# An attention and channel-mix kernel on eight cores: an earlier first load, folds in every subtile, later weights in twelve pieces, and another order in the first and the last tile

## The chip, the cores and the metric

One Trainium2 chip, all 8 cores. The batch has 8 sequences and each core computes one of them alone, with no exchange between cores. The metric is device microseconds of the slowest core, and the number given for a kernel is the median of its runs.

## The reference, cut to what matters

For each sequence x of 8192 rows and 1024 columns:

```
h   = layernorm(x)
q,k,v = h@Wq+bq, h@Wk+bk, h@Wv+bv          (16 heads of 64)
qp  = relu(q@rw)+1e-6 ; kp = relu(k@rw)+1e-6        (rw per head)
kv  = sum over all rows of kp^T v ; ks = sum over all rows of kp
att = (qp@kv) / (qp.ks + 1e-6) ; a = att@Wo + bo
x2  = x + layernorm(a)
h2  = layernorm(x2) ; hp = h2 shifted down by one row
xr  = mu_r*h2 + (1-mu_r)*hp ; xk likewise with mu_k
f   = sigmoid(xr@Wr^T) * (square(relu(xk@Wk^T)) @ Wv^T)
out = x2 + layernorm(f)
```

Since kv and ks are sums over all rows, a first pass over all 8192 rows has to end before any output can be computed.

## The kernel before, in words

**Preparation.** The host hands over x and its transpose xt, both float32. The weights Wk, Wv, Wq and Wo (`wkT`, `wvT`, `wqT`, `wo`) come in 32 row chunks, n = 0 to 31, through a float32 staging tile (`RST`, seen as `stg`). ScalarE sums each chunk (`w_sum`), VectorE takes the mean out (`centre`, semaphore `cen`), and TensorE multiplies a chunk of Wk or Wq by the per-head matrix rw, or transposes a chunk of Wv (`fold`), whose result goes back through PSUM (`fold_out`).

**First pass.** 64 subtiles of 128 rows. Subtile u has on TensorE `k_a(u)` (16 matmuls of 128x512), `v_a(u-3)` (16 of them) and `kv_a(u-4)` (8 small ones). VectorE evicts K (`k_out`) and clamps it (`k_max`), ScalarE evicts V and squares x for the layernorm, GpSimd adds up the sum of kp (`k_add`). `k_a` reads the transposed x in tiles of 512 rows (4 subtiles) that rotate over three buffers `XT[0..2]`. GpSimd asks for these (`xt_load`, two halves that convert float32 to bf16), so they go through the software queue q0; x itself, in 128-row pieces, and the weight chunks are asked for by SyncE (`x_load`, `w_load`) and go through the hardware queue q1. `xt_load(j+3)` is issued in GpSimd's turn of subtile 4j+6 once V of subtile 4j+3 is done, and is read from subtile 4j+12 on. Folds of Wq (n 16 to 23) stand in every second subtile from u = 10, Wo's centring (n 24 to 31) in every second one from u = 28. The three weights of the second half are loaded by GpSimd, 2 MB of bf16 each: Wr at u = 44, Wk at 47 and Wv at 50.

**Between the passes.** `S`, `C`, the sums' block-diagonal forms, the product of kv with Wo (`m_chunk`), and the first tile's Q (`q0`, `n0`), which reads `h1T`, the transposed x scaled by 1/std (`h1_scale`, four GpSimd multiplications).

**Second pass.** 16 tiles i of 512 rows, each of 4 subtiles. The order on TensorE is written out by hand: `o_b` (4 subtiles of att@Wo), then `v_b(i-1,s)` (the last product of the tile before) and `h_b(i,s)` (8 transposes of h2 into one PSUM bank) by turns, `q_b(i+1,c)` (8 chunks), `k_b(i,c)` and `n_b(i+1,c)` by turns, `r_b` (4 subtiles). `h_b(i,s)` waits until ScalarE has copied the transposes of s-1 out of that bank (`h_out`, semaphore `he`). `k_b(i,0)` waits for all eight chunks of xk. On VectorE a tile is `y_out`, `x2_of`, `h2_of` for four subtiles with `f_of(i-1,s)` between them, `d_of` (difference with the row before), `xk_of` x8, `xr_of` x8, then `kr_of`, `ks_of`, `q_norm` for each chunk. In tile 0 no `v_b` stands between the `h_b`, since there is no tile before it; in tile 15 there is no `q_b`, since there is none after it:

```
for s in range(NSUB):
    if i > 0:
        v_b(i - 1, s)
    h_b(i, s)
if i + 1 < NT:
    for c in range(NCH):
        q_b(i + 1, c)
```

The first transposed tile is asked for behind a wait for the fourth chunk of Wk:

```
g.wait_ge(sem["wst3"], 16)
xt_load(0, XT[0], "xt0")
```

Of the kernel before, what the change touches and what calls it, by code (L numbers as in the profile page):

```python
# [38 lines left out]
    "ph", "he", "dd", "xk", "xr", "hcol", "hzero",  # L39
# [5 lines left out]
def build_program(S, NT):  # L45
# [36 lines left out]
    with ExitStack() as ctx:  # L82
# [75 lines left out]
        hi = RW1[:, 0:1024]  # L158
        lo = RW1[:, 1024:2048]
        ksumB = f32(RW1[:, 2048:4096])  # L160
        bvk = f32(RW1[:, 4096:6144])
        kvTbd = RW1[:, 6144:7168].rearrange("p (c f) -> p c f", c=NCH)
# [49 lines left out]
        def tensor(pe):  # L212
# [79 lines left out]
            for u in range(LAG + 1, NU):  # L292
# [3 lines left out]
                if 10 <= u < 26 and u % 2 == 0:  # L296
                    fold(16 + (u - 10) // 2)
# [36 lines left out]
            def q_chunk(i, c, b):  # L334
# [4 lines left out]
                for kd in range(NCH):  # L339
                    ins = pe.matmul(bank(b), WQ[:, kd, c * 128:(c + 1) * 128],  # L340
                                    h1T[:, kd, :],
                                    start=(kd == 0), stop=(kd == NCH - 1))
# [69 lines left out]
            def v_b(i, s):  # L412
                pe.wait_ge(sem["ks"], 8 * (i + 1))
                if i == 0 and s == 0:
                    pe.wait_ge(sem["wvl"], 16)
# [38 lines left out]
            def k_b(i, c):  # L454
                if c == 0:
                    pe.wait_ge(sem["xk"], 8 * (i + 1))
                    if i == 0:
                        pe.wait_ge(sem["wfl"], 16)
# [25 lines left out]
            def r_b(i, s):  # L484
                if s == 0:
                    pe.wait_ge(sem["xr"], 8 * (i + 1))
                    if i == 0:
                        pe.wait_ge(sem["wrl"], 16)
# [30 lines left out]
        def vector(v):  # L519
# [88 lines left out]
            for u in range(LAG + 1, NU):  # L608
# [9 lines left out]
                if 8 <= u < 24 and u % 2 == 0:  # L618
                    centre(16 + (u - 8) // 2)
                if 28 <= u < 44 and u % 2 == 0:  # L620
                    centre(24 + (u - 28) // 2)
# [19 lines left out]
            v.wait_ge(sem["Sev"], 1)  # L641
            v.tensor_tensor(
# [119 lines left out]

            def xr_of(i, c):
# [18 lines left out]
            for i in range(NT):  # L782
# [9 lines left out]
                if i > 0:  # L792
                    f_of(i - 1, 0)
                x2_of(i, 3)
                h2_of(i, 2)
                if i > 0:
                    f_of(i - 1, 1)
                d_of(i, 0)
                h2_of(i, 3)
                if i > 0:  # L800
                    f_of(i - 1, 2)
                d_of(i, 1)
                if i > 0:
                    f_of(i - 1, 3)
                d_of(i, 2)
                d_of(i, 3)
                for c in range(NCH):
                    xk_of(i, c)
# [25 lines left out]
        def scalar(sc):  # L834
# [64 lines left out]
            for u in range(LAG + 1, NU):  # L899
                x_sq(u + 4)  # L900
                if 8 <= u < 24 and u % 2 == 0:
                    w_sum(16 + (u - 8) // 2)
                if 28 <= u < 44 and u % 2 == 0:
                    w_sum(24 + (u - 28) // 2)
                v_out(u - LAG)
                if 10 <= u < 26 and u % 2 == 0:
                    fold_out(16 + (u - 10) // 2, WQ)
# [113 lines left out]
            for i in range(NT):  # L1021
# [9 lines left out]
                if i > 0:  # L1031
                    sq_f(i - 1, 0)
                h_out(i, 1)
                if i > 0:
                    sq_f(i - 1, 1)
                h_out(i, 2)
                h_out(i, 3)
                if i + 1 < NT:
                    for c in range(NCH):
                        q_out(i + 1, c, 4 + c % 3)  # L1040
                        if i > 0 and c in (1, 3):
                            sq_f(i - 1, 2 + c // 2)
                elif i > 0:
                    sq_f(i - 1, 2)
                    sq_f(i - 1, 3)
# [21 lines left out]
        def gpsimd(g):  # L1067
# [21 lines left out]
            g.wait_ge(sem["wst3"], 16)  # L1089
# [16 lines left out]
            def h1_scale(i):  # L1106

                def part(k):
                    if k == 0:
                        g.wait_ge(sem["xt1"], 32 * (6 + i))  # L1110
                        g.wait_ge(sem["rBl"], 16 * (i + 1))
                    sl = slice(2 * k, 2 * k + 2)
                    g.tensor_tensor(h1T[:, sl, :], h1T[:, sl, :],  # L1113
# [5 lines left out]
            for u in range(NU):  # L1119
# [182 lines left out]
```

## Time and profile before

| what | value |
|---|---|
| median of 3 runs | 1773.46 us (1772.09 to 1778.17) |
| the profiled execution, its time | 1779.66 us |
| its span, slowest core (core 2) | 1778.1 us |
| spans of the 8 cores | 1764.0 to 1778.1 us |
| TensorE busy | 1668.3 us, 94% of the span |
| VectorE, ScalarE, GpSimd busy | 1023.3, 995.6, 334.5 us |

The span runs from the first to the last instruction of a core; the execution's own time is 1.6 us above the slowest span. Rows are of core 2 where no other core is named. In a timeline row the columns are start, duration (both us), engine, line, operation, output and inputs, shapes, count, and in brackets how long the engine had been idle before it and what ended that. A busy TensorE can still be slow, when its granted clock is low; the windows view has that clock as a share of full speed.

### The profile page before, as it was taken

To read this page: it belongs to the slowest core of one execution; us is meant where nothing else is said; L and a number is where in the kernel's file an instruction comes from. 1 tells how busy PE (TensorE), PEld (TensorE's weight loads), DVE (VectorE), ACT (ScalarE), POOL (GpSimd) and SP (SyncE) were. 2 spreads that over 40 slices of the span, in tenths; PEclk is the share of its full clock that TensorE was granted. 3 is DMA by queue.
4 is the path that set the end of the run, shared out by engine and by line. 5 is a ranking of instruction groups with operands and counts; after the bars stand their busy time and mean duration, and the time that the engine had idled before them with its cause. 6 is when DMAs were issued, how large, how long until landed. Compare 5 with 4: busy or idle time off the path is not lost.

```text
span 1778.1 us, 26332 instructions; the slowest of 8 cores (1764.0 to 1778.1 us)
## 1 busy us (share of the span) xinstructions
PE 1668.3 (94%) x8404; PEld 792.0 (45%) x8572; DVE 1023.3 (58%) x1423; ACT 995.6 (56%) x1684; POOL 334.5 (19%) x211
## 2 busy tenths in 40 slices
PE   2899999997998789999999999999999999999976
PEld 1444544443444344444444444444444444444433
DVE  4644434442325657567675676756767567675673
ACT  4444433332224557667676576766767657676663
POOL 1333333333342020120101201012010120101000
PEclk9999999998999899999999999999999999999998
DMA  9778587679831101240312403124131241312202
GB/s 264 191 209 124 122 164 130 125 72 191 164 48 31 30 7 25 101 124 8 118 25 101 125 14 111 27 99 125 18 108 30 96 125 15 111 28 92 95 1 95
DMA packets 80295, 164.04 MB, mean 92 GB/s; under 512 B 13344, under 2 KB 46112, under 8 KB 80160
## 3 DMA queue, kind: packets, MB, share of 16 engines
q1 hardware_dynamic: 43104, 121.97, 20.8%
q0 software_dynamic: 37056, 40.37, 18.2%
q8 instruction: 72, 1.18, 0.3%
q14 instruction: 63, 0.52, 0.1%
HBM read 168.58 MB, written 33.59 MB: 114 GB/s over the span
## 4 chain that ended last, share of the span: by engine, by line
PE 75%; ACT 13%; DMA 5%; issue 4%; DVE 2%; ACTq 0%; DVEq 0%; SPq 0%; POOL 0%; POOLq 0%
PE PS L236 46%; PE PS L340 12%; PE PS L471 12%; DMA RT<-xt 4%; ACT junk L971 4%; ACT junk L957 3%; ACT RT L988 2%; PE PS L347 1%; PE PS L267 1%; ACT RYF L999 1%; DVE RYF L696 1%; ACT rs L976 1%; PE PS L434 1%; ACT rs L961 1%; DMA RST<-wkT 1%
## 5 line engine op out<-in xcount | busy, mean ns | idle before, releaser
L236 PE MATMUL PS<-RW,RT 128*128 128x512 bf16 x996 | 231.6, 383 | 36.1 <-DMA RT<-xt 32.3
L471 PE MATMUL PS<-RV,RST 128*128 128x512 bf16 x1004 | 240.5, 381 | 9.2 <-DVE RV L758 8.2
L564 DVE SCALAR_TENSOR_TENSOR RYF<-PS,rstd,RKB 128x1024 bf16<-128x1024 f32 x64 | 82.2, 1284 | 282.3 <-PE PS L236 275.1
L236 PE MATMUL PS<-RV,RT 128*128 128x512 bf16 x1000 | 231.2, 381 | 3.3 <-DVE RV L538 2.1
L881 ACT ACTIVATE RYF<-PS,rstd 128x1024 bf16<-128x1024 f32 x64 | 71.2, 1113 | 289.2 <-PE PS L236 276.9
L236 PE MATMUL PS<-RST,RV 128*128 128x512 bf16 x1005 | 230.0, 388 | 1.1
L236 PE MATMUL PS<-RWC,RW 128*128 128x512 bf16 x997 | 228.6, 379 | 1.4
L236 PE MATMUL PS<-RWO,RT 128*128 128x512 bf16 x1001 | 224.3, 382 | 5.2 <-DVE RT L671 3.9
L340 PE MATMUL PS<-RT,RWQ 128*128 128x512 bf16 x1001 | 224.8, 381 | 1.2
L696 DVE TENSOR_TENSOR RYF<-PS,boB 128x1024 f32<-128x1024 f32 x64 | 78.4, 1224 | 225.0 <-PE PS L236 225.0
L1103 POOL TENSOR_TENSOR RKA<-RKA,RYF 128x1024 f32<-128x1024 f32 x64 | 142.3, 2223 | 301.9 <-DVE RYF L572 283.5
L1113 POOL TENSOR_TENSOR RT<-RT,rB 128x1024 bf16<-128x1024 bf16 x64 | 135.9, 2147 | 294.5 <-DVE RYF L749 271.0
L1084 POOL DMA_DIRECT2D RT<-xt x64 | 49.5, 777 | 671.0 <-PE PS L340 625.3
L236 PEld LDWEIGHTS PS<-RW,RT 128*128 128x128 bf16 x1024 | 98.2, 99 | 143.9 <-issue 40.8
L471 PEld LDWEIGHTS PS<-RV,RST 128*128 128x128 bf16 x1024 | 100.4, 98 | 130.2 <-issue 10.9
L236 PEld LDWEIGHTS PS<-RST,RV 128*128 128x128 bf16 x1024 | 101.9, 100 | 126.5 <-issue 24.1
L236 PEld LDWEIGHTS PS<-RWO,RT 128*128 128x128 bf16 x1024 | 100.7, 98 | 126.7 <-issue 7.5
L236 PEld LDWEIGHTS PS<-RV,RT 128*128 128x128 bf16 x1024 | 100.3, 98 | 123.0 <-issue 6.8
L340 PEld LDWEIGHTS PS<-RT,RWQ 128*128 128x128 bf16 x1024 | 99.8, 98 | 117.9 <-issue 2.2
L1058 ACT ACTIVATE RW<-PS 128x1024 bf16<-128x1024 f32 x64 | 65.5, 1023 | 152.6 <-PE PS L236 152.6
L236 PEld LDWEIGHTS PS<-RWC,RW 128*128 128x128 bf16 x1024 | 98.4, 98 | 110.1
L774 DVE TENSOR_SCALAR RW<-PS 128x512 bf16<-128x512 f32 x128 | 88.4, 691 | 86.2 <-PE PS L471 83.5
(111 smaller groups left out, 2012.4 us busy)
## 6 DMA issues: line engine op xcount, KB each, us to landing
RX<-x SPq DMA_DIRECT2D x128, 512.0 KB, 8.2
RT<-xt POOLq DMA_DIRECT2D x64, 512.0 KB, 11.1
out<-RYF SPq DMA_DIRECT2D x64, 512.0 KB, 5.9
RST<-wkT SPq DMA_DIRECT2D x8, 512.0 KB, 10.3
RST<-wvT SPq DMA_DIRECT2D x8, 512.0 KB, 27.9
RST<-wqT SPq DMA_DIRECT2D x8, 512.0 KB, 23.9
RST<-wo SPq DMA_DIRECT2D x8, 512.0 KB, 10.3
rB<-rsd SPq DMA_DIRECT2D x16, 256.0 KB, 3.2
```

The costliest lines, as they stand in the source:

```text
L236: ins = pe.matmul(p[:, half * 512:(half + 1) * 512], lhs(kd), rhs(kd, half), start=(kd == 0), stop=(kd == NCH - 1))
L340: ins = pe.matmul(bank(b), WQ[:, kd, c * 128:(c + 1) * 128], h1T[:, kd, :], start=(kd == 0), stop=(kd == NCH - 1))
L471: ins = pe.matmul(bank(b), WF[:, kd, c * 128:(c + 1) * 128], xk[:, kd, :], start=(kd == 0), stop=(kd == NCH - 1))
L564: v.scalar_tensor_tensor(KP[:, u % KPR, :], pair(pair_no("K", u)), rstd[:, u:u + 1], bkB[:, :], OP.mult, OP.add).then_inc(sem["kst"], 1)
L696: v.tensor_tensor(YF[:, s % 2, :], pair(s % 2), boB[:, :], OP.add).then_inc(sem["ye"], 1)
L774: v.tensor_scalar(kact[:, c, :], bank(4 + (2 * c + 2) % 3), 0.0, None, OP.max).then_inc(sem["kr"], 1)
L881: sc.activation(VV[:, u % VR, :], pair(pair_no("V", u)), AF.Copy, scale=rstd[:, u:u + 1]).then_inc(sem["vev"], 1)
L957: sc.activation(junk[:, 0, :], YF[:, s % 2, :], AF.Square, accum_out=ssy[:, n:n + 1]).then_inc(sem["sqy"], 1)
L971: sc.activation(junk[:, 0, :], xslot(n), AF.Square, bias=negm[:, n:n + 1], accum_out=ssx[:, n:n + 1]).then_inc(sem["sqx"], 1)
L1058: sc.activation(rr[:, s, :], pair(s % 2), AF.Sigmoid).then_inc(sem["sg"], 1)
L1103: g.tensor_tensor(kac, kac, KP[:, u % KPR, :], OP.add).then_inc(sem["kacc"], 1)
L1113: g.tensor_tensor(h1T[:, sl, :], h1T[:, sl, :], rB[:, :].unsqueeze(1).broadcast_to([128, 2, TT]), OP.mult).then_inc(sem["h1s"], 1)
```

## The change

- GpSimd issues `xt_load(0)` without waiting for a chunk of Wk.
- Wq is folded in each subtile from u = 10 to 17, and Wo is loaded, summed and centred in each subtile from u = 18 to 25 (its loads stand in SyncE's order at u = 12 to 19).
- The three later weights are loaded in twelve pieces of 512 KB (bf16), one every third subtile from u = 18 to 51, Wv first, then Wr, then Wk.
- The scaled xt of tile 1 has a buffer of its own, `h1T1`, in the lower half of `RW1`, loaded once all K are done; the load for tile 2 goes into `h1T` as soon as the first tile's Q is done. Small operands of the junction move to other regions. `h1_scale(1)` waits for tile 0's last `q_norm`; `h1_scale(2)` has no load ahead of it any more and follows Q of tile 1 at once.
- Tile 0: TensorE's order is Q of tile 1, with the four `h_b` behind its chunks 1 to 4; ScalarE's evictions of Q are put between its other work to match.
- Tile 15: TensorE's order is V0 H0 V1 H1 H2 H3 V2 V3; ScalarE does all `h_out` ahead of the `sq_f`.
- Tiles 0 and 15: xk is computed in halves of 256 rows (`xk_half`), the first half before the last two `d_of`; in tile 15 the last two `f_of` stand between xk and xr.

```diff
@@ tensor, PLAN
-        if 10 <= u < 26 and u % 2 == 0:
-            PLAN.append(("F", 16 + (u - 10) // 2))
+        if 10 <= u < 18:
+            PLAN.append(("F", 6 + u))
@@ tensor, second pass
-                for s in range(NSUB):
-                    if i > 0:
+                if i == 0:
+                    for c in range(NCH):
+                        q_b(1, c)
+                        if 1 <= c < 5:
+                            h_b(0, c - 1)
+                elif i + 1 < NT:
+                    for s in range(NSUB):
                         v_b(i - 1, s)
-                    h_b(i, s)
-                if i + 1 < NT:
+                        h_b(i, s)
                     for c in range(NCH):
                         q_b(i + 1, c)
+                else:
+                    v_b(i - 1, 0)
+                    h_b(i, 0)
+                    v_b(i - 1, 1)
+                    for s in range(1, NSUB):
+                        h_b(i, s)
+                    v_b(i - 1, 2)
+                    v_b(i - 1, 3)
@@ vector
+            def xk_half(i, c, half):
+                sl = slice(256 * half, 256 * half + 256)
+                v.wait_ge(sem["dd"], 4 * i + 2 * half + 2)
+                if c == 0 and half == 0 and i > 0:
+                    v.wait_ge(sem["pkf"], 8 * i)
+                ins = v.scalar_tensor_tensor(xk[:, c, sl], xr[:, c, sl],
+                                             mukc[:, c:c + 1], h2T[:, c, sl],
+                                             OP.mult, OP.add)
+                ins.then_inc(sem["xk" if half else "xk0"], 1)
...
+                else:
+                    x2_of(i, 3)
+                    h2_of(i, 2)
+                    if i > 0:
+                        f_of(i - 1, 0)
+                    d_of(i, 0)
+                    h2_of(i, 3)
+                    if i > 0:
+                        f_of(i - 1, 1)
+                    d_of(i, 1)
+                    for c in range(NCH):
+                        xk_half(i, c, 0)
+                    d_of(i, 2)
+                    d_of(i, 3)
                 for c in range(NCH):
-                    xk_of(i, c)
+                    if 0 < i < NT - 1:
+                        xk_of(i, c)
+                    else:
+                        xk_half(i, c, 1)
+                if i == NT - 1:
+                    f_of(i - 1, 2)
+                    f_of(i - 1, 3)
@@ scalar, second pass
+                if i == 0:
+                    q_out(1, 0, 4)
                 rstd_x2(i, 2)
+                if i == 0:
+                    q_out(1, 1, 5)
                 h_out(i, 0)
                 rstd_x2(i, 3)
-                if i > 0:
+                if i == 0:
+                    for s in range(1, NSUB):
+                        q_out(1, s + 1, 4 + (s + 1) % 3)
+                        h_out(0, s)
+                    for c in range(5, NCH):
+                        q_out(1, c, 4 + c % 3)
@@ gpsimd
-            g.wait_ge(sem["wst3"], 16)
             xt_load(0, XT[0], "xt0")
...
-                if u == 44:
-                    g.wait_ge(sem["cen"], 32)
-                    g.dma_start(WR, w_h["wr"].rearrange(
-                        "(c p) e -> p c e", p=128)).then_inc(sem["wrl"], 16)
...
+                if 18 <= u < 54 and u % 3 == 0:
+                    n = (u - 18) // 3
+                    if n == 0:
+                        g.wait_ge(sem["fold"], 24)
+                    if n == 4:
+                        g.wait_ge(sem["cen"], 32)
+                    nm, dst, sm = (("wvf", WV, "wvl"), ("wr", WR, "wrl"),
+                                   ("wkf", WF, "wfl"))[n // 4]
+                    cs = slice(2 * (n % 4), 2 * (n % 4) + 2)
+                    g.dma_start(dst[:, cs, :], w_h[nm].rearrange(
+                        "(c p) e -> p c e", p=128)[:, cs, :]
+                        ).then_inc(sem[sm], 16)
...
             g.wait_ge(sem["pk"], NU)
+            xt_load(1, h1T1, "xt0")
+            g.wait_ge(sem["kst"], NU)
...
             g.wait_ge(sem["pq"], 8)
-            xt_load(1, h1T, "xt1")
+            xt_load(2, h1T, "xt1")
+            g.wait_ge(sem["qn"], 8)
             for k in range(4):
                 h1_scale(1)(k)
@@ sync
-                if 24 <= u < 32:
-                    w_load(24 + u - 24)
+                if 12 <= u < 20:
+                    w_load(12 + u)
```

## Rows read from the trace of the kernel before

**Rows 1.** The page: its span, and TensorE's busy time.
```profile
span 1778.1 us, 26332 instructions; the slowest of 8 cores (1764.0 to 1778.1 us)
...
PE 1668.3 (94%) x8404; PEld 792.0 (45%) x8572; DVE 1023.3 (58%) x1423; ACT 995.6 (56%) x1684; POOL 334.5 (19%) x211
```

**Rows 2.** Waits of TensorE: waiting line, releaser, total us, times, longest; core 2.
```profile
PE PS L236 <- DMA RT<-xt: 32.3, 3, 20.9
```

**Rows 3.** The same wait on core 6, the shortest core.
```profile
PE PS L236 <- DMA RT<-xt: 25.7, 2, 21.2
```

**Rows 4.** Timeline of GpSimd and TensorE, start of the kernel.
```profile
13.89 1.67 POOL L1084 DMA_DIRECT2D RT<-xt  x2 [10.45 <-DMA RST<-wkT]
...
23.30 1.06 PE L283 MATMUL PS<-RRW,RYF 128*128 128x128 bf16 x8
45.21 5.13 PE L236 MATMUL PS<-RW,RT 128*128 128x512 bf16 x15 [20.86 <-DMA RT<-xt]
...
72.27 3.62 PE L236 MATMUL PS<-RW,RT 128*128 128x512 bf16 x16
```

**Rows 5.** The chain that ended last, start of the kernel: start us, us, what.
```profile
14.82 29.67 DMA RT<-xt
```

**Rows 6.** Software queue from 25 to 60 us: packets, MB, share of 16 engines.
```profile
q0 software_dynamic: 1340, 1.33, 33.8%
```

**Rows 7.** Windows: stretch, length, busy by engine, TensorE clock, DMA share, GB/s.
```profile
60.00:76.00 16.00, 13.22 (x85) 6.97 (x85) 12.60 (x17) 8.44 (x13) 9.36 (x6) 1.00 0.42 84
...
110.00:380.00 270.00, 268.47 (x1496) 133.36 (x1523) 111.20 (x161) 109.53 (x166) 97.78 (x56) 1.00 0.69 129
...
438.00:448.00 10.00, 6.14 (x23) 2.52 (x24) 0.85 (x1) 0.00 (x0) 0.00 (x0) 0.67 1.09 183
```

**Rows 8.** Chain that ended last, around 400 us.
```profile
395.73 45.99 DMA RT<-xt
```

**Rows 9.** Timeline of TensorE at the end of that stretch.
```profile
441.86 4.98 PE L236 MATMUL PS<-RW,RT 128*128 128x512 bf16 x16 [9.53 <-DMA RT<-xt]
```

**Rows 10.** Software queue from 380 to 480 us, as in Rows 6.
```profile
q0 software_dynamic: 6708, 9.85, 78.1%
```

**Rows 11.** DMA issues from 110 to 380 us: count, KB each, median us to landing.
```profile
RT<-xt POOLq DMA_DIRECT2D x18, 512.0 KB, 18.2
```

**Rows 12.** Timeline of TensorE in tile 0.
```profile
569.78 16.22 PE L236 MATMUL PS<-RWO,RT 128*128 128x512 bf16 x62 [3.95 <-DVE RT L671]
...
598.18 15.71 PE L340 MATMUL PS<-RT,RWQ 128*128 128x512 bf16 x63
613.72 1.89 PE L471 MATMUL PS<-RV,RST 128*128 128x512 bf16 x7
...
634.01 13.97 PE L236 MATMUL PS<-RST,RV 128*128 128x512 bf16 x63
```

**Rows 13.** Timeline of ScalarE in tile 0: h_out and q_out.
```profile
591.21 1.01 ACT L988 ACTIVATE RT<-PS 128x1024 bf16<-128x1024 bf16 x1
...
601.95 0.69 ACT L930 ACTIVATE RT<-PS,bqF 128x512 bf16<-128x512 f32 x1 [2.44 <-PE PS L340]
```

**Rows 14.** Timeline of VectorE and GpSimd in tile 0.
```profile
600.42 5.39 DVE L758 SCALAR_TENSOR_TENSOR RV<-RV,colsb,RT 128x512 bf16<-128x512 bf16 x8
605.73 5.38 DVE L765 SCALAR_TENSOR_TENSOR RV<-RV,colsb,RT 128x512 bf16<-128x512 bf16 x8
...
622.98 9.30 POOL L1113 TENSOR_TENSOR RT<-RT,rB 128x1024 bf16<-128x1024 bf16 x4 [6.99 <-DMA RT<-xt]
```

**Rows 15.** VectorE's lines of q_norm and ks_of, whole span: duration ns min/median/max.
```profile
L671 DVE SCALAR_TENSOR_TENSOR RT<-RT,RKA x128: 677/684/2622, 553.5 to 1670.2; 128x512 bf16<-128x512 bf16 x128
...
L779 DVE TENSOR_TENSOR RW<-RW x128: 407/415/1755, 618.6 to 1737.8; 128x512 bf16<-128x512 bf16 x128
```

**Rows 16.** Timeline of TensorE, tile 15: last transposes, K, R.
```profile
1712.19 0.61 PE L434 MATMUL PS<-idn,RKB 128*128 128x128 bf16 x8
1720.98 15.78 PE L471 MATMUL PS<-RV,RST 128*128 128x512 bf16 x63 [8.18 <-DVE RV L758]
1736.59 13.98 PE L236 MATMUL PS<-RST,RV 128*128 128x512 bf16 x62
```

**Rows 17.** Timeline of VectorE in tile 15: f_of.
```profile
1712.60 1.22 DVE L727 SCALAR_TENSOR_TENSOR RYF<-PS,RW 128x1024 f32<-128x1024 f32 x1 [3.15 <-PE PS L236]
```

More of the change, by code:

```diff
@@ L156, in build_program @@
         rwf = f32(RYF[:, 5120:6144]).rearrange("p (c f) -> p c f", c=NCH)
[L158 to L162, printed above, removed]
+        hi = RW1[:, 4096:5120]
+        lo = RW1[:, 5120:6144]
+        ksumB = f32(RW1[:, 6144:8192])
+        bvk = f32(RKA)
+        kvTbd = RKB[:, 0:1024].rearrange("p (c f) -> p c f", c=NCH)
+        h1T1 = RW1[:, 0:4096].rearrange("p (c t) -> p c t", c=NCH)
         ksbd = rwbd
@@ L295, in tensor @@
                 kv_a(u - LAG - 1)
-                if 10 <= u < 26 and u % 2 == 0:
-                    fold(16 + (u - 10) // 2)
+                if 10 <= u < 18:
+                    fold(6 + u)
                 if u == 26:
@@ L617, in vector @@
                     x_neg(n)
[L618 to L621, printed above, removed]
+                if 8 <= u < 16:
+                    centre(8 + u)
+                if 18 <= u < 26:
+                    centre(6 + u)
                 if u == 27:
@@ L900, in scalar @@
                 x_sq(u + 4)
[L901 to L904, printed above, removed]
+                if 8 <= u < 16:
+                    w_sum(8 + u)
+                if 18 <= u < 26:
+                    w_sum(6 + u)
                 v_out(u - LAG)
-                if 10 <= u < 26 and u % 2 == 0:
-                    fold_out(16 + (u - 10) // 2, WQ)
+                if 10 <= u < 18:
+                    fold_out(6 + u, WQ)
                 if u == 46:
@@ L1027, in scalar @@
                 rstd_y(i, 3)
+                if i == 0:
+                    q_out(1, 0, 4)
                 rstd_x2(i, 2)
+                if i == 0:
+                    q_out(1, 1, 5)
                 h_out(i, 0)
                 rstd_x2(i, 3)
-                if i > 0:
+                if i == 0:
[4 more added lines that the diff above has]
+                        q_out(1, c, 4 + c % 3)
+                elif i + 1 < NT:
                     sq_f(i - 1, 0)
-                h_out(i, 1)
-                if i > 0:
+                    h_out(i, 1)
                     sq_f(i - 1, 1)
-                h_out(i, 2)
-                h_out(i, 3)
-                if i + 1 < NT:
+                    h_out(i, 2)
+                    h_out(i, 3)
                     for c in range(NCH):
                         q_out(i + 1, c, 4 + c % 3)
-                        if i > 0 and c in (1, 3):
+                        if c in (1, 3):
                             sq_f(i - 1, 2 + c // 2)
-                elif i > 0:
-                    sq_f(i - 1, 2)
-                    sq_f(i - 1, 3)
+                else:
+                    for s in range(1, NSUB):
+                        h_out(i, s)
+                    for s in range(NSUB):
+                        sq_f(i - 1, s)
                 if i > 0:
@@ L1106, in h1_scale @@
             def h1_scale(i):
+                buf = h1T1 if i == 1 else h1T
                 def part(k):
                     if k == 0:
[L1110 removed]
+                        if i == 1:
+                            g.wait_ge(sem["xt0"], 32 * 7)
+                        else:
+                            g.wait_ge(sem["xt1"], 32 * (6 + i - (i > 1)))
                         g.wait_ge(sem["rBl"], 16 * (i + 1))
                     sl = slice(2 * k, 2 * k + 2)
[L1113 removed]
+                    g.tensor_tensor(buf[:, sl, :], buf[:, sl, :],
                                     rB[:, :].unsqueeze(1).broadcast_to(
```

38 lines of the change are left out of this document (15 added, 23 removed), and 1 row of the table SEMS.

## The prediction

> **What bounds the kernel now.** I read the page first: TensorE is busy for 94% of the span [rows 1], so only its idle or slow stretches can be won. The waits of TensorE come next, and then, for each long wait, the timeline and the chain around it. The reader is to see four places.
>
> Start: the folds of Wk end at 24.4 us, then TensorE idles 20.9 us until the first transposed tile lands [rows 4]. That load was issued at 13.9 us and took 29.7 us [rows 5], in DMA engines that are busy throughout.
>
> Middle: the wait for xt has 11.4 us besides the one at the start, 32.3 less 20.9 [rows 2]; on core 6 it is 4.5, 25.7 less 21.2 [rows 3]. One xt load took 46 us [rows 8], against a median of 18.2 in the stretch before [rows 11], because three 2 MB weight loads share its queue. TensorE then idles 9.5 us [rows 9] and comes back at a granted clock of 0.67, between the levels of 1.2 and 2.4 GHz, for that window [rows 7]; its next K takes 4.98 us [rows 9] against 3.62 [rows 4], and the V behind it is slow in part. I put 2.5 us on that, so the place costs 14 us on core 2 and about 6 on core 6.
>
> Tile 0: the output product ends at 586.0 and Q begins at 598.2 [rows 12]. Between them stand only four transposes, each behind a chain of VectorE and ScalarE. K begins at 613.7 and R at 634.0 [rows 12].
>
> Tile 15: the last transposes are at 1712.2, K waits 8.2 us for xk and starts at 1721.0, and 15.8 us later comes R [rows 16], of which K takes some 1.9 more than R's 13.98 for as many matmuls.
>
> **The change, part by part.** *First load.* Its issue moves from 13.9 to about 3.5 us, 10.4 earlier. It now shares the engines with all of Wk. The software queue had a third of their time [rows 6], so with the same share the load again takes 29.7 us and lands near 34. Wk slips: its transfer, some 15 us within the 24.4 to the end of the folds, runs at two thirds of its rate, so the folds end by 32 and stay under the load. K(0) starts near 34.5 instead of 45.2. Does this last? K(4), at 72.3 [rows 4], needs all of Wv, 8 pieces of x and the second transposed tile. From 60 to 76 us the DMA share is only 0.42 [rows 7], so 9.3 us of engine time lie free and the same bytes can be there that much earlier; x and Wv follow in the same queue. From 110 us TensorE is busy 268.5 of 270 us [rows 7], so a gain here goes to the end undiminished. I take 9.5 us; bounds 4 (the saturated queues give half back) and 15 (the load, against an emptier queue, lands at the end of the folds).
>
> *Folds and Wo in each subtile* add no work. A subtile takes 7.36 us (32 matmuls of 0.216, which is 13.8 us over 64, and 0.45 for the small ones). ScalarE and VectorE were each busy about 110 of 270 us [rows 7], 3 us in a subtile, with a fold or a centring in some; at twice that, 6 us, they would still fit. Hidden, 0. If a weight chunk came late, TensorE has the next K or V and the small matmuls, about 4 us, before the PSUM pair is wanted, and past that it is paid one to one: a loss of 4 as the other bound.
>
> *Twelve pieces.* In 380 to 480 us q0 used 78.1 us of engine time for 9.85 MB in 6708 packets [rows 10], of which about 3072 are the three weights. At 160 ns for an xt packet (141 from 25 to 60 us, 0.338x35x16/1340, [rows 6], somewhat more here) the other 3636 take 36 us, which leaves about 42 us for the weights, 3.5 for a piece. Over the 243 us of u = 18 to 51 that is 0.17 on a share of 0.69 [rows 7]: 0.86 at most. A piece ahead of an xt load adds 3.5 to 6 us to its 18.2 [rows 11]. How long may it take? In the stall, 46.0 less the 9.5 idle [rows 8, 9] is 36.5 us. 24 is well below, so the stall goes without a new one: 14 us on core 2, 6 on core 6. GpSimd issues twelve times instead of three, under 1 us each, in idle time. Bounds: 14 saved, or 4 where two of the pieces still meet a late xt.
>
> *Tile 0.* After 586.0 TensorE has Q(0), Q(1) at once (8 matmuls of 0.216, 1.73 each), H0 at 589.5, Q(2). ScalarE now has two `q_out` of 0.69 ahead of the first `h_out` [rows 13], which moves it from 591.2 to about 592.5; its end frees the bank for H1 at 593.6, and by the same chain (a `q_out` and an `h_out`, 1.7, and the last rstd, 1.8) H2 comes at 597, H3 at 599.3, and Q(7) ends at 605. On VectorE the first half of xk hides before that; the last `d_of` is at 602 and eight halves at 0.40 (half of 5.39/8 and some fixed cost, [rows 14]) end at 605.5. K starts near 605.6, 8.1 earlier. But VectorE still has eight xr (5.4 us) and the K chunks rotate over banks that `kr_of` must free. And GpSimd's `h1_scale(2)`, no longer behind a load, now starts at 605, just over these xr. The four scales overlapped the kr, ks and q_norm before, for 9.3 us [rows 14], and four VectorE operations with two SBUF inputs were stretched, up to 2622 and 1755 ns from 684 and 415 [rows 15]: about 6 us in sum. xr has the form of L671. So xr ends near 617.5 instead of 611, the second `n_b` goes at 619 where it went at 617.4, and from there no scale disturbs: 6 chunks at 1.94 give R at 630.5, and about 1 us more for a low clock after the wait. Gain 2.5 us; bounds 9 (no stretching of xr) and -2 (clock lost longer).
>
> The Trainium skill says in "SBUF — State Buffer", section "Who interferes with whom", that a VectorE instruction with two SBUF inputs contends with a GpSimd instruction that reads SBUF, and that one of them then blocks for the whole of the other. The stretched rows agree as far as they go, but no row here has xr under a scale. By the rule tile 0 gives 2.5; if only q_norm and ks_of were hit, it would give about 8.5 and the sum would be 6 us larger.
>
> *Tile 15.* H2 and H3 wait only for the bank and the rstd, not for V2, V3, so H3 falls near 1707.6 instead of 1712.2. V2 and V3 (6.9 us) then fill TensorE to 1714.5, while VectorE does first halves, two d and second halves, to 1714.8. K starts at 1715.0, 6 us earlier, at full clock. Then two `f_of` of 1.2 [rows 17] and xr of 5.4 [rows 14] stand before the first kr: 1722.6, while TensorE can do three chunks (5.2 us) without one. It waits about 3.3 us and the other chunks follow: R at 1732.3 instead of 1736.6. Gain 4.5 with rounding for the clock; bounds 1 and 8. What follows R, the last `f_of` and the last stores, is unchanged.
>
> The other fourteen tiles keep their order.
>
> **The sum.** 9.5 + 14 + 2.5 + 4.5 = 30.5 us off the profiled execution, 1779.7: 1749. That execution is 6.2 above the median, 1773.5, and the spread of its cores is largely the middle stall. A core with the small stall gains 6 + 16.5 = 22.5 from 1764: 1741.5. The slowest core should lie between the two, so with a little off for the stall being smaller in the median run I say 1747, 1.5% below the median.
>
> **Rivals.**
> 1. The transposed loads are late elsewhere. For: DMA share 0.69 already [rows 7], more to come at u = 18 to 20 where Wo's last chunks and the first pieces coincide. Against: 24 us needed of 36.5. Price: the middle gain falls from 14 to about 4: 1757 to 1760. Chance 0.1.
> 2. The early first load is handed back: Wk and x come later by what xt takes, and K(4) or the folds of Wq wait. For: engines saturated from 4 to 60 us. Against: 9.3 us free after it. Price: 5 to 9 us less: 1752 to 1756. Chance 0.13.
> 3. xr is not stretched, and tile 15 gives its upper bound: 6 to 9 us more: 1738 to 1741. Chance 0.15.
> 4. Slower: one mechanism, twelve pieces that each push an xt load past its 36.5 us. It decides once a load takes twice its 18.2. Each late load costs its wait and about 2.5 us of low clock; eight tiles late by 2.5 us each cost 40 us, over the 30.5 won with the old stall counted: 1783. Chance 0.03.
> 5. It does not do what it says: the first load stays tied to the saturated queues, the middle stall returns in smaller form, and tiles 0 and 15 are held by VectorE in any order: within 0.3% of before. Chance 0.04.
>
> My forecast has 0.55, its own range 1742 to 1753. A measurement of this kernel tells about 0.3%, 5 us, from no change. The range of 1736 to 1761 takes in cases 1 to 3. Faster 0.93, within 0.3% 0.04, slower 0.03.
>
> **What would show it.** In the changed kernel's profile: K(0) at 33 to 36 us, K(4) near 62; no TensorE wait on xt of more than 1 us after the first; xt landings below 30 us from 170 to 410 us; Q of tile 1 directly behind the output product, K of tile 0 8 us earlier relative to it, then a wait of some 8 us at the second `n_b` with xr durations near 2 us under L1113; in tile 15 a K wait under 1 us and a wait of 3 us at its fourth chunk. The prediction is wrong above all if K(4) has not moved by about as much as K(0), or if xt is late again.

## The result, and the profile after

The changed kernel takes 1754.40 us, the median of 4 runs (1753.86 to 1758.12); the kernel before, beside it, 1772.78 (1772.05 to 1778.17). The ratio is 0.9893, with a 95% interval of 0.9875 to 0.9911: 18.4 us by the medians, 1.1% by the ratio, faster. The forecast was 1747 with a range of 1736 to 1761, its own part of it 1742 to 1753. It was made against one profiled execution of 1779.7 us, from which it took 30.5; the profiled execution of the changed kernel takes 1758.12, which is 21.5 less. Its median core ends at 1748.7 us, and core 1, the slowest, at 1756.3.

In some executions four of the cores were granted a lower clock and took longer; medians and ratios leave these out, except that in four of the runs below (the first x pieces ahead, xr mixed, and the first of the two runs each with the scales behind the additions and with the last scale held) some of cores 4 to 7 stood at 0.98 or less in every execution, the kernel before included, so that these ratios are less sure than their intervals say.

The page: span and the busy time of TensorE, to be laid beside [rows 1]. The span is 21.8 us shorter, and 84 us of it TensorE is still idle.

```profile
span 1756.3 us, 26543 instructions; the slowest of 8 cores (1747.2 to 1756.3 us)
...
PE 1672.7 (95%) x8572; PEld 790.8 (45%) x8572; DVE 1024.4 (58%) x1439; ACT 995.8 (57%) x1684; POOL 345.0 (20%) x220
```

The waits of TensorE on core 1, the view of [rows 2] (waiting line, releaser, total us, times, longest):

```profile
PE PS L226 <- DVE RWC L544: 29.0, 10, 9.9
PE PS L435 <- ACT RT L1031: 14.5, 18, 1.9
PE PS L237 <- DMA RT<-xt: 6.0, 1, 6.0
PE PS L318 <- DVE RW L650: 4.7, 1, 4.7
PE PS L348 <- DVE RW L800: 4.0, 1, 4.0
PE PS L237 <- DVE RT L686: 4.0, 1, 4.0
PE PS L472 <- DVE RW L800: 2.7, 1, 2.7
```

The three waits on xt have become one, and 32.3 us of it have become 6.0. But the first row, folds that wait for a centred chunk of Wk or Wv, is 29.0 us long. In the kernel before, core 2, it was half of that:

```profile
PE PS L225 <- DVE RWC L531: 15.4, 8, 9.9
```

Two more waits have another place or size: 4.7 us at the column sums that close the first pass, where of the kernel before core 4 had 4.9 and core 2 none, and 4.0 us at the second `n_b` of tile 0, where before the last two `n_b` waited 1.6 and 2.7.

The start, TensorE on core 1 (start, duration, line, operation, count, idle before and its releaser), beside [rows 4]:

```profile
33.39 1.06 PE L284 MATMUL PS<-RRW,RYF 128*128 128x128 bf16 x8
40.47 6.08 PE L237 MATMUL PS<-RW,RT 128*128 128x512 bf16 x16 [6.01 <-DMA RT<-xt]
49.85 1.01 PE L226 MATMUL PS<-idn,RWC 128*128 128x128 bf16 x8 [3.31 <-DVE RWC L544]
...
52.29 5.29 PE L237 MATMUL PS<-RW,RT 128*128 128x512 bf16 x16 [0.18 <-DVE RYF L577]
...
74.21 3.62 PE L237 MATMUL PS<-RW,RT 128*128 128x512 bf16 x16
```

K(0) starts at 40.5 instead of 45.2, and K(4) at 74.2, where it was 72.3. On the eight cores K(0) is at 39.1 to 40.7 us (44.7 to 46.8 before) and K(4) at 72.3 to 74.6 (71.5 to 74.3 before). The first load brought nothing that reaches K(4).

Where it went can be followed. The chain that ended last had the load of xt here [rows 5]; now it has a piece of x, and behind it ScalarE, which squares the last piece of x and then sums the first chunk of Wv, for which the first fold of Wv waits (core 1; start, us, what, then ScalarE's timeline):

```profile
8.98 32.28 DMA RX<-x
```
```profile
45.76 1.15 ACT L904 ACTIVATE junk<-RX,negm 128x1024 bf16<-128x1024 f32 x1
...
47.63 1.06 ACT L885 ACTIVATE junk<-RST 128x1024 bf16<-128x1024 f32 x1
```

On all eight cores ScalarE comes to that sum without idle time, so Wv's chunk was there, and starts it at 46.0 to 47.7 us, where it was 37.8 to 39.3 before. The fold then waits, and TensorE's granted clock falls to 0.50, its lower level of 1.2 GHz, just when K(1) runs:

```profile
50.00:55.00 5.00, 4.58 (x23) 2.38 (x22) 3.97 (x5) 2.72 (x5) 1.94 (x2) 0.50 0.96 308
```

K(1) takes 4.6 to 5.7 us on the eight cores, and took 3.61 on all of them before. In the mean of the cores K(0) is 5.7 us earlier, the first fold of Wv 1.7 us earlier, and K(4) 0.5 us later.

The engines by windows on core 1, the view of [rows 7] (window, its length, then PE, PEld, DVE, ACT and POOL busy with their counts, granted clock, DMA share, GB/s):

```profile
4.00:60.00 56.00, 24.04 (x140) 13.96 (x141) 27.79 (x34) 25.28 (x41) 4.41 (x5) 0.94 1.00 279
60.00:76.00 16.00, 13.44 (x86) 6.97 (x85) 13.86 (x20) 8.46 (x14) 7.55 (x5) 1.00 0.36 72
110.00:380.00 270.00, 270.00 (x1527) 133.50 (x1525) 112.04 (x163) 108.89 (x165) 103.10 (x65) 1.00 0.79 147
380.00:480.00 100.00, 100.00 (x542) 48.47 (x541) 38.34 (x54) 33.33 (x50) 35.31 (x23) 1.00 0.79 134
```

The DMA engines are at a share of 1.00 from 4 to 60 us; then they have room, 0.36, as they had before, 0.42 [rows 7]. In the middle TensorE is busy without a gap from 110 to 480 us, at full clock. With the pieces the DMA share there is 0.79 instead of 0.69.

From K(4) to the end of the first pass (the column sums) six of the eight cores need 452.8 to 453.5 us, core 2 456.6 and core 1 457.7. Before it was 467.8 on core 2 and 459.1 on core 6, the two cores that the prediction costed, and 459.1 to 471.3 over all eight.

The end of the first pass, core 1: on GpSimd the load that tile 0 needs and the scaling that waits for it, then TensorE at the column sums and the product after them.

```profile
483.08 1.52 POOL L1137 DMA_DIRECT2D RT<-xt  x2
...
515.00 2.14 POOL L1170 TENSOR_TENSOR RT<-RT,rB 128x1024 bf16<-128x1024 bf16 x1 [17.15 <-DMA RT<-xt]
```
```profile
531.88 0.58 PE L318 MATMUL PS<-RW,ones 128*128 128x512 bf16 x1 [4.73 <-DVE RW L650]
```

That load took 32 us here; on core 3 it took some 17, and TensorE did not wait. The 4.7 us lie within the 457.7 of core 1, and the low clock after them makes the stretch from the column sums to the output product 32.0 us instead of 29.7.

Tile 0, TensorE on core 1, beside [rows 12]:

```profile
563.89 15.66 PE L237 MATMUL PS<-RWO,RT 128*128 128x512 bf16 x64 [3.95 <-DVE RT L686]
579.39 3.62 PE L341 MATMUL PS<-RW,RWQ 128*128 128x512 bf16 x16
...
599.37 1.89 PE L472 MATMUL PS<-RV,RST 128*128 128x512 bf16 x8 [0.99 <-ACT RT L973]
...
607.18 0.59 PE L348 MATMUL PS<-RT,RRW 128*128 128x512 bf16 x1 [3.98 <-DVE RW L800]
607.56 3.62 PE L472 MATMUL PS<-RV,RST 128*128 128x512 bf16 x8
...
621.46 13.98 PE L237 MATMUL PS<-RST,RV 128*128 128x512 bf16 x64
```

From the start of the output product to K it is 35.5 us (43.9 before), from K to R 22.1 (20.3), together 57.6 where core 2 needed 64.2 and core 6 65.4. All eight cores now need 57.1 to 58.0.

VectorE and GpSimd in that stretch, core 1, beside [rows 14]:

```profile
598.93 5.39 DVE L791 SCALAR_TENSOR_TENSOR RV<-RV,colsb,RT 128x512 bf16<-128x512 bf16 x8
604.42 1.93 DVE L856 COPY RT<-RT 128x8 bf16<-128x8 bf16 x1
606.25 1.27 DVE L800 TENSOR_SCALAR RW<-PS 128x512 bf16<-128x512 f32 x2
607.45 1.23 DVE L805 TENSOR_TENSOR RW<-RW 128x512 bf16<-128x512 bf16 x1
608.60 2.62 DVE L686 SCALAR_TENSOR_TENSOR RT<-RT,RKA 128x512 bf16<-128x512 bf16 x1
611.90 1.61 DVE L805 TENSOR_TENSOR RW<-RW 128x512 bf16<-128x512 bf16 x1
...
598.65 14.57 POOL L1170 TENSOR_TENSOR RT<-RT,rB 128x1024 bf16<-128x1024 bf16 x4 [26.32 <-PE PS L341]
```

The eight xr (L791) run under the four scales at 5.39 us, their old time. The scales take 14.57 us where they took 9.30 [rows 14], and most of the excess lies in one of them (duration ns min/median/max):

```profile
L1170 POOL TENSOR_TENSOR RT<-RT,rB x4: 2126/2454/7654, 598.6 to 610.6; 128x1024 bf16<-128x1024 bf16 x4
```

7.65 less 2.13 us is 5.5, about as long as the eight xr together.

Tile 15, TensorE on core 1, beside [rows 16]:

```profile
1688.45 8.19 PE L237 MATMUL PS<-RWC,RW 128*128 128x512 bf16 x32
1696.47 5.34 PE L472 MATMUL PS<-RV,RST 128*128 128x512 bf16 x24
1704.54 10.37 PE L472 MATMUL PS<-RV,RST 128*128 128x512 bf16 x40 [2.73 <-DVE RW L800]
1714.75 13.98 PE L237 MATMUL PS<-RST,RV 128*128 128x512 bf16 x64
```

From the output product to K it is 33.8 us, 5.0 less than before; from K to R 18.3, 2.3 to 2.7 more. After three chunks K waits 2.73 us, and its last five take 10.37 us, where forty matmuls at R's pace (64 in 13.98) take 8.7: the granted clock is 0.70 from 1704.5 to 1710 us.

### The profile page after: what moved, and what is told of

Its sections match the earlier page's. It is cut to its first block, busy times and chain, and to the rows that moved or that the text cites. A ratio compares the mean times of both kernels' runs of the same rounds, so it can differ in the third digit from the quotient of the medians.

```text
span 1756.3 us, 26543 instructions; the slowest of 8 cores (1747.2 to 1756.3 us)
## 1 busy us (share of the span) xinstructions
PE 1672.7 (95%) x8572; PEld 790.8 (45%) x8572; DVE 1024.4 (58%) x1439; ACT 995.8 (57%) x1684; POOL 345.0 (20%) x220
## 3 DMA queue, kind: packets, MB, share of 16 engines
q1 hardware_dynamic: 43104, 121.97, 21.4%
## 4 chain that ended last, share of the span: by engine, by line
PE 77%; ACT 13%; issue 4%; DVE 3%; DMA 2%; SPq 0%; ACTq 0%; DVEq 0%; POOL 0%; POOLq 0%
PE PS L237 48%; PE PS L472 12%; PE PS L341 12%; ACT junk L1014 4%; ACT junk L1000 3%; DMA RX<-x 2%; ACT RT L1031 2%; PE PS L348 2%; PE PS L268 2%; ACT RYF L1042 1%; DVE RYF L711 1%; ACT rs L1019 1%; PE PS L435 1%; ACT rs L1004 1%; DVE RV L791 1%
## 5 line engine op out<-in xcount | busy, mean ns | idle before, releaser
L472 PE MATMUL PS<-RV,RST 128*128 128x512 bf16 x1024 | 244.6, 383 | 3.7 <-DVE RW L800 2.7
L237 PE MATMUL PS<-RW,RT 128*128 128x512 bf16 x1024 | 235.6, 384 | 7.6 <-DMA RT<-xt 6.0
L237 PE MATMUL PS<-RST,RV 128*128 128x512 bf16 x1024 | 223.6, 379 | 0.0
L341 PE MATMUL PS<-RT,RWQ 128*128 128x512 bf16 x960 | 210.8, 379 | 0.0
L1137 POOL DMA_DIRECT2D RT<-xt x62 | 48.2, 779 | 635.5 <-PE PS L341 591.7
L341 PEld LDWEIGHTS PS<-RT,RWQ 128*128 128x128 bf16 x960 | 93.0, 98 | 109.4
```

Source lines behind the costliest of these rows:

```text
L237: ins = pe.matmul(p[:, half * 512:(half + 1) * 512], lhs(kd), rhs(kd, half), start=(kd == 0), stop=(kd == NCH - 1))
L341: ins = pe.matmul(bank(b), WQ[:, kd, c * 128:(c + 1) * 128], (h1T1 if i == 1 else h1T)[:, kd, :], start=(kd == 0), stop=(kd == NCH - 1))
L472: ins = pe.matmul(bank(b), WF[:, kd, c * 128:(c + 1) * 128], xk[:, kd, :], start=(kd == 0), stop=(kd == NCH - 1))
```

## The experiments

Each ratio is against the kernel before, run on the same chip.

**Was the early load worth anything?** First the changed kernel with the one wait put back:

```diff
+            g.wait_ge(sem["wst3"], 16)
             xt_load(0, XT[0], "xt0")
```

> The changed kernel with one edit undone: the first transposed load waits for the fourth chunk of Wk again. Theory 1 (bytes): the DMA engines are saturated from 4 to 64 us in either order, so what the early load wins at K(0), 5.8 us, is paid back at the first fold of Wv, since the x pieces behind it land about 11 us later. K(0) goes back to 45 to 46 us, the first fold of Wv stays at 49 to 51, K(4) at 72 to 74, and the time is 1754 within 2 us of the changed kernel. Theory 2 (the gain is carried): K(4) comes 5 to 6 us later than now and the time is 1760.

Measured: 1754.21 us, ratio 0.9893 (0.9874 to 0.9912), that of the whole change. K(0) is back at 44.7 to 46.6 us, K(4) stays at 72.2 to 74.6. Then the reverse, the kernel before with only that wait removed:

> The kernel before with only the wait ahead of the first transposed load taken out. Theory 1 (bytes): 1773 within 2 us, K(0) near 40 us, K(4) at 73 to 75. Theory 2 (carried): 1767.

Measured: 1773.7 us, ratio 1.0002 (0.9989 to 1.0016). K(0) at 39.2 to 40.8, K(4) at 71.8 to 75.2. The start of core 3 of this run:

```profile
40.29 5.35 PE L236 MATMUL PS<-RW,RT 128*128 128x512 bf16 x16 [3.91 <-DMA RT<-xt]
50.10 0.61 PE L225 MATMUL PS<-idn,RWC 128*128 128x128 bf16 x8 [4.46 <-DVE RWC L531]
```

The first fold of Wv is at 50.1 here, at 49.9 in the changed kernel, and at 50.2 on core 2 of the kernel before. So the early load is worth 5.8 us at K(0) and nothing at K(4), in either kernel: shown both ways.

**Why is it given back?** The idle time moves from K(0) to the folds of Wv. One idea was that only the sum of the bytes counts and the order in the queue is free; another that x itself is what is late. To tell them apart, the first x pieces were asked for ahead of Wk's last four chunks:

```diff
-            for n in range(8):
+            for n in range(4):
                 w_load(n)
...
-            for n in range(8, 16):
+            for n in range(4, 16):
                 w_load(n)
```

> The changed kernel with the first four pieces of x asked for ahead of the last four chunks of Wk. Theory 1 (bytes in sum): the first fold of Wv comes when the bytes before it have landed, whatever their order; K(0) may even be later, K(4) stays at 73 to 75 us and the time within 1.5 us of 1754. Theory 3 (x alone): K's first eviction and the sums of Wv stand behind x piece 3, which landed at 45 us; with it early K(4) comes 3 to 4 us earlier and the time falls to 1751.

Measured: ratio 0.9957 (0.9932 to 0.9983), less than half of the gain left. K(0) is at 44 to 47 us and K(4) at 79 to 82, 7 us later. On core 0:

```profile
46.09 5.05 PE L237 MATMUL PS<-RW,RT 128*128 128x512 bf16 x15 [0.90 <-ACT RW L892]
57.12 1.01 PE L226 MATMUL PS<-idn,RWC 128*128 128x128 bf16 x8 [5.98 <-DVE RWC L544]
```

Now Wk's last chunks hold K(0), and Wv's folds come 7 us later. The first idea falls: the order matters. The second is not settled, since with Wk late the order of the work hides what x is worth: VectorE has x's sums behind Wk's last folds, and the squares of x, for whose pieces nothing waited, start only at 49.0 us on core 0. The other suspect was SP, which may ask for a Wv chunk only when a staging buffer of Wk is centred. The first four chunks of Wv were therefore asked for without that wait, into parts of the x buffer that are free until then:

```diff
+        def wsrc(n):
+            return X[:, n - 4, :] if 8 <= n < 12 else stg[:, n % 8, :]
...
-                if n >= 8:
+                if n >= 12:
...
+            sy.wait_ge(sem["cen"], 12)
             for n in range(4, 8):
                 x_load(n)
```

The last lines hold back x pieces 4 to 7, whose places are taken until then.

> The changed kernel with the first four chunks of Wv staged in four idle slots of the x tile, so that their loads are asked for without waiting until chunks of Wk are centred; x pieces 4 to 7 wait for those four instead. It tells why the early first load gave nothing. Theory 1 (bytes): the engines are saturated whatever is asked for, Wk's last chunks, x 0 to 3 and Wv share them, and asking for Wv still earlier takes from Wk and x: K(4) stays at 73 to 75 us or comes later. Theory 4 (gate): Wv was late only because its loads were issued late, 12.7 to 36.6 us instead of 9.9 to 25; then the first fold of Wv comes near 45 and K(4) at 67 to 69, and the time falls by 5.

Measured: ratio 0.9901 (0.9879 to 0.9922), the same. The first Wv fold is at 48.3 to 49.8 on the eight cores (48.2 to 49.9 in the changed kernel), 0.5 us earlier in the mean, and K(4) at 72.0 to 74.2. The window from 40 to 50 us, core 1:

```profile
40.00:50.00 10.00, 5.05 (x23) 2.12 (x21) 4.61 (x10) 7.70 (x14) 1.72 (x2) 0.94 0.43 174
```

The DMA share is 0.40 to 0.47 there on all cores, against 0.96 to 1.00 in the changed kernel, and the fold comes no sooner. So it waited neither for Wv's bytes nor, from 40 us on, for free engines. What is left is x: the early transposed tile goes ahead of its first four pieces while the engines are full, VectorE's last wait for one of them ends at 39.8 to 41.4 us instead of 32.8 to 34.4, and ScalarE has the sums of Wv behind the squares of x. This is read from the traces of all cores. No run put the sums ahead of the squares, so what the early load would then be worth is open. How the engines divide themselves between loads that are outstanding in both queues was not measured.

**The parts.** The kernel before with only the folds and Wo in each subtile and the twelve pieces:

```diff
-                if 10 <= u < 26 and u % 2 == 0:
-                    fold(16 + (u - 10) // 2)
+                if 10 <= u < 18:
+                    fold(6 + u)
...
-                if u == 44:
...
+                if 18 <= u < 54 and u % 3 == 0:
```

> The kernel before with only the folds and Wo in each subtile and the twelve pieces. My theory: the wait for xt around 430 us goes, K(4) to the end of the first pass takes 453 us on every core instead of 459 to 473, and the time falls by 8 to 11 us, to 1762 to 1765, with the profile's slowest core at about 1765. Rival: most of the middle is paid by the junction, where the load for the first tile's Q lands late on some core, and the time falls by less than 5.

Measured: 1762.31 us, ratio 0.9938 (0.9920 to 0.9956), 11 us less. K(4) to the column sums is 452.8 to 455 us on all cores, and past the first load no core waits on xt for more than 1.5 us. And the changed kernel's tiles 0 and 15 and its loads at the end of the first pass, with the wait, the three large loads and the folds as before:

```diff
+            g.wait_ge(sem["wst3"], 16)
...
-                if 18 <= u < 54 and u % 3 == 0:
...
+                if u == 44:
+                    g.wait_ge(sem["cen"], 32)
+                    g.dma_start(WR, w_h["wr"].rearrange(
...
```

> The kernel before with only the buffer of its own for tile 1 and the new orders of tiles 0 and 15: no early first load, the three 2 MB loads and the folds as before. My theory: tile 0 gives 6.5 us and tile 15 2.5 us on each core wherever the middle stall lies, so 9 us, 1763 to 1765, and with the 8 to 11 of the weights alone this makes up the whole change without the first load. Rival: the parts overlap, and this one alone gives under 5.

Measured: 1765.1 us, ratio 0.9948 (0.9929 to 0.9967). The stall is back and differs from core to core, 1.7 to 18.4 us. On core 4, the slowest at 1770.6, the first load is 21.4 of this row and the stall 18.4:

```profile
PE PS L237 <- DMA RT<-xt: 39.8, 3, 21.4
```

0.9938 x 0.9948 x 1.0002 = 0.9888, against 0.9893 for the whole. The parts add up within their intervals of about 0.002 each way.

**The late load before tile 0.** On core 1 of the changed kernel, GpSimd stood at `h1_scale(0)` while the last `k_add`, and behind them the column sums, waited. The scales were put behind the last `k_add`:

```diff
-                if u >= NU - 4:
-                    h1_scale(0)(u - (NU - 4)) if u < NU - 1 else None
-            h1_scale(0)(3)
+            for k in range(4):
+                h1_scale(0)(k)
```

> The changed kernel with the four h1_scale(0) of GpSimd behind its last k_add instead of between the last ones. In the changed kernel's slowest core the xt load for the first tile landed 32 us after its issue, GpSimd stood on it, k_add(63) came late and TensorE waited 4.7 us for the column sums and lost clock: 7 us against the other cores. My theory: which core this meets varies, the time is set by it, and with the scales last the time falls by 2 to 5 us, to 1749 to 1752, and no core waits on line 650 any more. Rival: the slowest core is set by something else (late xt in the first pass), and the time stays within 1 us of 1754; or the scales, now later, hold up Q of the first tile and it rises.

Measured: ratio 0.9902 (0.9862 to 0.9941). The wait at the column sums is gone on all cores, but the interval is too wide for 2 to 5 us. The same kernel on another chip:

> The same kernel as the one with h1_scale(0) behind the last k_add alone, again, since that comparison was disturbed. My theory: 1750 to 1753, the wait on line 650 on no core. Rival: within 1 us of 1754, since a core that meets a late xt in the first pass (up to 5 us in the runs so far) sets the time just as often.

Measured: 1755.11 us, ratio 0.9897 (0.9882 to 0.9912), the same as the whole change. That gain did not come. The wait on L650 is gone, but the slowest core, core 0 at 1755.5, now waits 3.4 us for an xt tile in the first pass, besides the first load:

```profile
PE PS L237 <- DMA RT<-xt: 7.7, 2, 4.3
```

**Who pays in tile 0?** If the scales under xr cost the time, they should be held back until the first half of the chunks is through:

```diff
+                    else:
+                        g.wait_ge(sem["ks"], 8)
+                        g.wait_ge(sem["qn"], 16)
```

> The changed kernel with h1_scale(2) of GpSimd held until the last ks and q_norm of tile 0's K phase. In the changed kernel four scales took 14.6 us there and one copy, two ks and one q_norm of VectorE were stretched by 5.7 us together. My theory: without them TensorE's wait at the second n_b falls from 4.0 to about 2.2 us and the second and third n_b come earlier, R of tile 0 starts 3 to 4 us earlier after the output product (54 us instead of 57.6), and the time falls by 3 to 4. Rival: the wait is set by xr before kr, which was not stretched, and the gain is under 1.5.

No ratio came of it. Output product to R in tile 0 took 55.0 to 55.8 us on cores 0 to 3, and 53.4 on three of the others, where the changed kernel has 57.1 to 58.0. The same kernel on another chip:

> The same kernel as the one with h1_scale(2) held alone, again on a comparison that can be read. Output product to R of tile 0 was 55.3 us on undisturbed cores there, against 57.6. My theory now: 2.3 us on every core and a time of 1752. Rival: the 0.6 to 1.5 us that the spread of the cores hides leave nothing that can be told from 1754.

Measured: 1750.5 us, ratio 0.9873 (0.9856 to 0.9889). By the ratios that is 3.5 us under the changed kernel, though the two intervals overlap. Output product to R is 53.1 to 55.9 us, K to R 18.0 to 19.6. Core 7, VectorE and GpSimd:

```profile
592.56 5.38 DVE L791 SCALAR_TENSOR_TENSOR RV<-RV,colsb,RT 128x512 bf16<-128x512 bf16 x8
598.05 0.19 DVE L856 COPY RT<-RT 128x8 bf16<-128x8 bf16 x1
598.15 1.29 DVE L800 TENSOR_SCALAR RW<-PS 128x512 bf16<-128x512 f32 x2
599.36 0.41 DVE L805 TENSOR_TENSOR RW<-RW 128x512 bf16<-128x512 bf16 x1
599.69 0.69 DVE L686 SCALAR_TENSOR_TENSOR RT<-RT,RKA 128x512 bf16<-128x512 bf16 x1
...
614.21 8.41 POOL L1170 TENSOR_TENSOR RT<-RT,rB 128x1024 bf16<-128x1024 bf16 x4 [48.24 <-DVE RW L805]
```

Alone, the four scales take 8.41 us and no VectorE operation is stretched. xr takes 5.38 with scales or without. So the overlap costs the copy, the two `ks_of` and the `q_norm` 5.7 us together (1.93, 1.23, 1.61 and 2.62 against 0.19, 0.41, 0.41 and 0.69) and xr nothing.

**The xr in one piece.** What is left is that all eight xr stand ahead of the first `kr_of`. With the scale held as above, each xr was put directly ahead of its `kr_of`, in tiles 0 and 15:

```diff
-                    xr_of(i, c)
...
+                    if mixed:
+                        xr_of(i, c)
```

> The kernel with h1_scale(2) held, and besides in tiles 0 and 15 each xr chunk put directly ahead of its kr chunk instead of all eight xr ahead of the first kr. My theory: K(3) of tile 15 no longer waits 2.7 us behind xr and keeps its clock, K to R of tile 15 takes 14 us instead of 18.3; in tile 0 K to R takes 17 to 18 us, bound by VectorE's 2.2 us a chunk, instead of 22. Against the kernel with the scale held alone 3 to 5 us less, against the changed kernel 6 to 8: 1746 to 1748. Rival: VectorE is the bound in both tiles in either order and the mix gives under 1.5.

Measured: ratio 0.9868 (0.9825 to 0.9911), too wide to tell it from the scale held alone. The traces are clearer: output product to R in tile 0 is 52.9 to 53.7 us, K to R 17.6, and in tile 15 K to R is 14.3 instead of 18.3, on all cores.

**All of it,** the scales behind the additions, the last scale held, xr mixed:

> All three repairs on the changed kernel: h1_scale(0) behind the last k_add, h1_scale(2) held until tile 0's last q_norm, and xr mixed with kr in tiles 0 and 15. In the runs so far, on undisturbed cores, output product to R of tile 0 fell from 57.6 to 53.0 us and K to R of tile 15 from 18.3 to 14.3. My theory: 4.6 + 4.0 from these and 0 to 3 from the scales at the junction, so 1744 to 1747, about 8 to 10 below the changed kernel, ratio to the kernel before 0.983 to 0.986. Rival: the slowest core is set by a late xt in the first pass on some core, which eats up to 5 of it: 1750.

Measured: ratio 0.9836 (0.9819 to 0.9852), 1743.5 to 1745.6 us: the fastest version, some 10 us under the changed kernel. Core 6, the slowest at 1742.8, TensorE in tile 15:

```profile
1686.80 13.97 PE L472 MATMUL PS<-RV,RST 128*128 128x512 bf16 x63 [0.66 <-DVE RV L784]
1701.09 1.24 PE L237 MATMUL PS<-RST,RV 128*128 128x512 bf16 x5 [0.32 <-DVE RV L791]
```

K runs through without a gap.

## Why the prediction held, and where it did not

The time lies in the range, 7 us above the forecast of 1747 and 1.4 above its own part of the range. Of the four terms, one failed entirely, one was too large, one too small, and one held. That the range held is in part luck: the 9.5 us of the start are missing, and tile 0 gave back 4 to 6 of them for a reason that the forecast had the other way round.

**The start, 9.5 forecast, 0 measured: the step that failed.** K(0) came 5.8 us earlier, not 10.7, and K(4) not at all: rival 2, given back in full. Its time, 1752 to 1756, is where the result lies; it had a chance of 0.13. The failed step is the sentence that from 60 to 76 us "9.3 us of engine time lie free and the same bytes can be there that much earlier". A free stretch behind a saturated one does not say that the saturated one can hand over sooner. From 4 to 60 us the engines had nothing free in either kernel. The load itself, issued at 3.7 us, took some 36 us, where I had let it take its 29.7 again. Moved forward, it pushed the sum of Wk's last chunk from 19.8 to 30.4 us, and ScalarE's first square of x from 28.2 to 39.6. I had kept K(0) to K(4) at its 27 us; it became 33.7. The path that the forecast left out is the one to the first fold of Wv: four squares of x and rstd on ScalarE, and only then the sum of Wv's chunk. Before, that sum started at 37.8 to 39.3 us and the fold stood behind K(0) alone; now it starts 8 us later and the fold waits 3 to 5 us behind K(0). Of the two low clocks, the one of K(0), 6.08 us against 3.62, is hidden by this wait; the one of K(1), 5.29 against 3.61, is paid, and takes the 1.7 us by which the first fold of Wv had become earlier.

**The middle, 14 on core 2 and 6 on core 6: held.** K(4) to the column sums fell by 6.3 on core 6, and where it stays free of waits it is 452.8 us, 15.0 less than core 2 had. The weights alone give 11 us in the median. The detail that xt loads between 170 and 410 us would all land within 30 us did not hold: the longest is 24 to 36 us, over 34 on four of eight cores. But 36.5 was the margin, and the longest xt wait after the first is 2.0 us (core 2), where I had said 1 at most. Core 1 lost 7 us of its gain to a load no term had, the one of `h1_scale(0)`: 4.7 in the wait and 2.3 in the low clock. Core 4 of the kernel before had the same wait, 4.9 us.

**Tile 0, 2.5 forecast, 6.7 to 8.3 measured: mis-sized.** K came 8.4 us earlier against the output product (8.1 forecast), and K to R grew by 1.8 where I had it at 5.6. xr was not stretched: rival 3 in its first half. The Trainium skill says in "SBUF — State Buffer", section "Who interferes with whom", that one of the two engines blocks for the whole of the other's instruction. The trace agrees in kind, one scale of 7.65 us beside others of 2.13, and goes further: that scale was held through all eight xr, not through one instruction. Which engine is held there was the opposite of what I had put into the sum. The four VectorE operations behind xr were stretched, by 5.7 us together, and the wait at the second `n_b` is 4.0 us, where I had some 8.

**Tile 15, 4.5 forecast, 2.4 to 2.7 measured: too large.** K came 5.0 earlier, not 6.0, and K to R takes 18.3 where I had 17.3: the wait at the fourth chunk is 2.73 (3.3 forecast), but the low clock after it adds 1.6, for which the sum had nothing. The mixed order shows that 4.0 us were to be had there.

**What no term had.** On the profiled executions the balance is: K(4) +1.9, first pass with the wait at its end -10.2, from there to the output product +2.3, tile 0 -6.7, tiles 1 to 14 -6.9, tile 15 -2.4, together -22.0 for a span 21.8 shorter. The -6.9 is no effect of the change: cores 2 and 3 of before needed 1048.1 us from R of tile 0 to the output product of tile 15, the six others 1040.6 to 1042.3, all cores after need 1041.2 to 1041.4. Core 6, without that, went from 1764.0 to 1748.1: +0.8, -6.3, -8.3, +0.5, -2.7. So a core that was hardly stalled gained 16 us, where I had said 22.5; the median over the runs gained 18.4, since the kernel before is set by whichever core is stalled most.

## What to carry to other kernels

Where the DMA engines are saturated, a load moved ahead is paid by those behind it. Look for the first point behind which TensorE runs on without waits, follow back what each step up to it waits for last, the order of work on VectorE and ScalarE included, and judge the moved load by that point; an earlier first product says nothing, and here even free DMA engines from 40 us on did not. Cutting large loads into pieces spread over the time pays on the slowest core, and the room is read from the longest landing that still caused no wait. A run of VectorE operations that stands ahead of the first link of a pipeline is better mixed into it, one by one, and a GpSimd operation on the same memory is better held until the pipeline runs: the two, with the first scales moved, brought 10 us on top of the 18 of this change.

## What was not expected of the hardware

- Eight VectorE operations with two SBUF inputs, back to back, kept their 5.39 us under GpSimd's multiplication, and GpSimd was held: 14.57 us for four, 8.41 alone, with one of the four at 7.65. For the operations right behind them it was the other way: a copy of 0.19 us took 1.93, a multiplication of 0.41 took 1.61. What decides which of the two is held was not measured.
- A wait of 3.3 us after K(0) had already run at a low clock was followed by a second low stretch: 0.50 from 50 to 55 us, on core 1. Where K(0) came late, after some 20 us of idle time, K(1) took its 3.61 us on every core, in the kernel before and with the wait put back.
- The same transposed tile at the same place, two loads of 512 KB, took 17 us on one core and 32 on another. With the large stalls gone, this sets which core is slowest: on core 1 it cost a wait of 4.7 us, and where that wait was removed, another late load took its place on core 0, with a wait of 3.4 us.
- From 4 to 60 us a core moved 277 to 282 GB/s in the kernel before and in the changed one, and 278 with the early load alone (core 3), though they asked for different bytes first.
